# A state-space scan in half-channel slots: scan input in matmul memory, C rows spread by DMA, all state sums on TensorE

### What does this kernel compute?

```python
xz = x @ in_proj_w.T                                   # x: 8 x 512 x 256, layer-normalised
x_ssm, z = jnp.split(xz, 2, axis=-1)                   # 512 channels each
xc = silu(causal_conv(x_ssm, conv_w, 4 taps) + conv_b)
xp = xc @ x_proj_w.T                                   # 33 values per token
dt_r, Bv, Cv = xp[..., :1], xp[..., 1:17], xp[..., 17:]
dt = softplus(dt_r @ dt_proj_w.T + dt_proj_b)
dA = jnp.exp(dt[..., None] * -jnp.exp(A_log))          # 512 channels x 16 states
dBx = dt[..., None] * Bv[:, :, None, :] * xc[..., None]
h_t = dA_t * h_{t-1} + dBx_t                           # recurrence over the 512 tokens
y_t = sum over the 16 states of h_t * C_t
y = (y + xc * D) * silu(z) @ out_proj_w.T
```

### What was edited?

Each state's step becomes two slots of two channel blocks each: 32 slots a batch, first all 16 states of blocks 0 and 1, then those of blocks 2 and 3. VectorE writes the input product dBx into PSUM and the scan reads it from there; it weighs nothing any more. The state and dA have rings of four half-size buffers. The rows of C go to DRAM and come back by DMA, spread over all partitions, into `c_rows`; GpSimd alone multiplies the states with them. TensorE sums all states of all blocks through the identity, two slots later. A row of B is spread in one product, since the high and the low part of `xp` now lie on different partitions of one operand. The z projection moves to the start of the batch that uses it, and the gating and step sizes go by halves.

```diff
-        B_BANK, C_BANK, TAIL, HEAD = 4, 5, (6, 3), (7, 2)
-        FIRST_BANK = dict(xnT=(6, 7), x=(0, 1, 2, 3), conv=(4, 5, 6, 7), xp=(0,), dt=(1, 2, 3, 0), z=(6, 7, 6, 7))
+        HALF = CB // 2
+        SLOTS = 2 * NS
+        RING, GROUP = 4, 4
+        Y_BANK, DBX_BANK, B_BANK = 0, 2, 4
+        EVEN, ODD = (6, 7), (7, 6)
+        FIRST_BANK = dict(xnT=(6, 7), x=(0, 1, 2, 3), conv=(4, 5, 6, 7), xp=(0,), dt=(1, 2, 3, 0))
...
-        xp = sb("xp", [XP + 1, S])
-        xp_high, xp_low = ([sb(f"xp_{part}{n}", [XP, S], F32R) for n in range(2)] for part in ("high", "low"))
-        xc, zs, dt, du = ([sb(f"{name}{n}", [P, CB, S]) for n in range(2)] for name in ("xc", "zs", "dt", "du"))
-        dA, dBx, h = ([sb(f"{name}{n}", [P, CB, S]) for n in range(2)] for name in ("dA", "dBx", "state"))
-        OWN = CB // 2
-        c_copy = [sb(f"c_copy{n}", [P, S]) for n in range(2)]
-        y_part = [sb(f"y_part{n}", [P, CB - OWN, S]) for n in range(2)]
+        xp = sb("xp", [XPP + 1, S])
+        xp_parts = [sb(f"xp_parts{n}", [XPP, S], F32R) for n in range(2)]
+        xc, dt, du = ([sb(f"{name}{n}", [P, CB, S]) for n in range(2)] for name in ("xc", "dt", "du"))
+        zs = sb("zs", [P, CB, S])
+        yz = sb("yz", [P, CB, S])
+        c_rows = sb("c_rows", [P, NS, S])
+        dA, h = ([sb(f"{name}{n}", [P, HALF, S]) for n in range(RING)] for name in ("dA", "state"))
...
+        def half(v, f):
+            return v[:, f * HALF:(f + 1) * HALF, :]
...
+            def store_c(b):
+                sp.wait_ge(xp_done, b * 2 + 2)
+                sp.dma_start(d["c_rows"][bass.ds(b, 1)].rearrange("b n s -> n b s"), xp[1 + NS:1 + 2 * NS, :].unsqueeze(1)).then_inc(c_stored, 16)
+                sp.wait_ge(c_stored, b * 16 + 16)
+                sp.sem_inc(held, 1)
+            def load_c(b, q, weighed=None):
+                at = slice(q * GROUP, (q + 1) * GROUP)
+                rows = d["c_rows"][bass.ds(b, 1), at].rearrange("b n s -> b (n s)").partition_broadcast(P)
+                if weighed is not None:
+                    sp.wait_ge(hc_done, weighed)
+                sp.dma_start(c_rows[:, at, :].rearrange("p n s -> p (n s)").unsqueeze(1), rows).then_inc(c_loaded[q], 16)
...
             def turn(i, par, has_tail, has_head):
+                b, c = i + 1, i - 1
                 if has_head:
                     sp.wait_ge(ln_x.out_done, i * TT + TT)
-                    load_x(i + 1)
+                    load_x(b)
                 if has_tail:
-                    tail(i - 1)
+                    load_c(i, 3, i * SLOTS)
+                    residual(c)
+                if has_head:
+                    store_c(b)
+                    for q in range(3):
+                        load_c(b, q, i * SLOTS + NS + GROUP * (q + 1))
...
-            def weigh(i, n, par):
-                c, y = c_copy[n % 2][:, :].unsqueeze(1).to_broadcast([P, CB - OWN, S]), y_part[par]
-                state = h[n % 2][:, OWN:CB, :]
-                pool.wait_ge(scan_done, i * NS + n + 1)
-                pool.wait_ge(c_copied, i * NS + n + 1)
-                if n == 0:
-                    pool.tensor_tensor(y[:, :, :], state, c, ALU.mult).then_inc(y_part_done, 1)
-                else:
-                    pool.tensor_tensor(state, state, c, ALU.mult).then_inc(hc_part_done, 1)
-                    pool.wait_ge(hc_part_done, i * (NS - 1) + n)
-                    pool.wait_ge(y_part_done, i * NS + n)
-                    pool.tensor_tensor(y[:, :, :], y[:, :, :], state, ALU.add).then_inc(y_part_done, 1)
+                pool.tensor_tensor(half(yz, f), half(yz, f), half(zs, f), ALU.mult).then_inc(yz_done, 1)
+            def weigh(i, s):
+                n, state = s % NS, h[s % RING][:, :, :]
+                pool.wait_ge(scan_done, i * SLOTS + s + 1)
+                if s < NS and n % GROUP == 0:
+                    pool.wait_ge(c_loaded[n // GROUP], i * 16 + 16)
+                pool.tensor_tensor(state, state, c_rows[:, n, :].unsqueeze(1).to_broadcast([P, HALF, S]), ALU.mult).then_inc(hc_done, 1)
...
-            def spread(bank, r, par, done):
-                one = ident_r[0:XP, r:r + 1].to_broadcast([XP, P])
-                pe.matmul(ps[:, bank, :], one, xp_high[par][:, :], start=True, stop=False)
-                pe.matmul(ps[:, bank, :], one, xp_low[par][:, :], start=False, stop=True).then_inc(done, 1)
-            def spread_b(b, n, par, first=False):
-                if n == 0:
+            def spread_b(b, s, par, first=False):
+                row = 1 + s % NS
+                if s == 0:
                     pe.wait_ge(xp_low_done, b + 1)
                 if not first:
-                    pe.wait_ge(dBx_done, b * NS + n)
-                spread(B_BANK, 1 + n, par, b_psum)
-            def spread_c(b, n, par, first=False):
-                if not first:
-                    pe.wait_ge(hc_done, b * NS + n)
-                spread(C_BANK, 1 + NS + n, par, c_psum)
-            def sum_y(i, n, par, has_tail):
-                pe.wait_ge(hc_done, i * NS + n + 1)
-                if n == 0 and has_tail:
-                    pe.wait_ge(skip_done, i * CB)
-                for m in range(OWN):
-                    mm = pe.matmul(ps[:, m, :], ident[:, :], h[n % 2][:, m, :], start=(n == 0), stop=(n == NS - 1))
+                    pe.wait_ge(dBx_done, b * SLOTS + s - 1)
+                pe.matmul(ps[:, B_BANK + s % 2, :], pick[:, row:row + 1].to_broadcast([XPP, P]), xp_parts[par][:, :],
+                          start=True, stop=True).then_inc(b_psum, 1)
+            def sum_y(i, s, after_half):
+                n, f = s % NS, s // NS
+                pe.wait_ge(hc_done, i * SLOTS + s + 1)
+                if n == 0 and after_half:
+                    pe.wait_ge(skip_done, (i * CH + f) * HALF)
+                for m in range(HALF):
+                    mm = pe.matmul(ps[:, Y_BANK + m, :], ident[:, :], h[s % RING][:, m, :], start=(n == 0), stop=(n == NS - 1))
...
             def turn(i, par, has_tail, has_head):
                 b, c = i + 1, i - 1
-                for n in range(NS):
-                    if n + 2 < NS:
-                        spread_b(i, n + 2, par)
+                for s in range(SLOTS):
+                    if s + 2 < SLOTS:
+                        spread_b(i, s + 2, par)
                     elif has_head:
-                        spread_b(b, n + 2 - NS, 1 - par)
-                    if n + 1 < NS:
-                        spread_c(i, n + 1, par)
-                    elif has_head:
-                        spread_c(b, 0, 1 - par)
+                        spread_b(b, s + 2 - SLOTS, 1 - par)
+                    if s < CB:
+                        project_z(i, s, has_tail)
                     if has_head:
-                        if n in (3, 4):
-                            project_x(b, 2 * n - 6)
-                        elif n in (5, 6, 7, 8):
-                            convolve(b, n - 5)
-                        elif n == 9:
-                            project_xp(b, 1 - par)
-                        elif n == 10:
-                            project_dt(b, 0)
-                            project_dt(b, 1)
-                        elif n in (12, 13):
-                            project_z(b, n - 11)
-                    sum_y(i, n, par, has_tail)
-                    if has_head and n == 2:
-                        turn_input(b, False)
+                        if s == 5:
+                            turn_input(b)
+                        elif 10 <= s < 14:
+                            project_x(b, s - 10, has_tail)
+                        elif 14 <= s < 22:
+                            convolve(b, (s - 14) // 2, range(0, 2) if s % 2 == 0 else range(2, 4))
+                        elif s in (23, 24):
+                            project_xp(b, 1 - par, range(2 * (s - 23), 2 * (s - 22)))
+                        elif s in (26, 27):
+                            project_dt(b, 2 * s - 52)
+                            project_dt(b, 2 * s - 51)
                     if has_tail:
-                        if n in (1, 2):
-                            project_out(c, n - 1)
-                        elif n == 6:
-                            turn_x2(c)
-                        elif n in (8, 9):
-                            select(c, n - 8)
-                    if has_head:
-                        if n in (3, 4):
-                            project_x(b, 2 * n - 5)
-                        elif n == 10:
-                            project_dt(b, 2)
-                            project_dt(b, 3)
-                        elif n in (11, 13):
-                            project_z(b, 3 * (n - 11) // 2)
+                        if 6 <= s < 10:
+                            project_out(c, s - 6, b if has_head else None)
+                        elif s == 28:
+                            turn_x2(c, b if has_head else None)
+                        elif s in (29, 30):
+                            select(c, s - 29)
```

(267 more changed lines are left out.)

212 lines of the change are left out of this document (90 added, 122 removed).

### What does the profiler show before the change?

The page is one execution under the profiler, slowest core; times in us unless marked ns, Lnnn a source line. Parts: engine busy times, 40 slices in busy tenths (PEclk is TensorE's granted clock), DMA queues, the critical chain, the costliest instruction groups (busy, mean ns, idle before and its releaser), DMA issues. The chain is left out here.

```text
span 4358.8 us, 54031 instructions
## 1 busy us (share of the span) xinstructions
PE 3803.9 (87%) x15744; PEld 2541.1 (58%) x15744; DVE 3630.8 (83%) x4012; ACT 2029.6 (47%) x3761; POOL 2849.6 (65%) x2524
## 2 busy tenths in 40 slices
PE   6777867867765599999999999999999999999787
PEld 2233323323322377777777777777777777777676
DVE  5999999999998478877887887887888788778598
ACT  4544535535443244544444444444444444444433
POOL 2758668567594366766766766766766766766444
PEclk8877877877876799999999999999999999999898
DMA  1000000000000300100100100100100100000101
GB/s 39 0 10 15 24 5 19 24 5 19 15 5 20 131 13 12 41 14 10 41 14 10 41 14 10 41 14 10 41 14 10 41 14 10 20 14 15 31 29 44
DMA packets 48726, 97.83 MB, mean 22 GB/s; under 512 B 3570, under 2 KB 33138, under 8 KB 46228
## 3 DMA queue, kind: packets, MB, share of 16 engines
q1 hardware_dynamic: 47620, 92.94, 6.2%
q0 software_dynamic: 1040, 4.19, 0.2%
HBM read 80.34 MB, written 16.78 MB: 22 GB/s over the span
## 5 line engine op out<-in xcount | busy, mean ns | idle before, releaser
L702 DVE TENSOR_TENSOR_SCAN state<-dA,dBx 128x2048 f32<-128x2048 f32 x128 | 726.8, 5678 | 25.9 <-POOL y_part L289 21.3
L1234 ACT ACTIVATE prob<-ps_b,negmax 128x512 f32<-128x512 f32 x512 | 346.1, 687 | 652.3 <-DVE negmax L1353 652.3
L286 POOL TENSOR_TENSOR state<-state,c_copy 128x1024 f32<-128x1024 f32 x120 | 345.5, 2879 | 374.8 <-DVE state L702 374.8
L1347 DVE TENSOR_TENSOR vg<-ps_b,gates 128x1024 f32<-128x1024 f32 x256 | 313.5, 1224 | 253.1 <-PE ps_b L1072 241.1
L961 POOL TENSOR_TENSOR qk_full<-vg 128x512 f32<-128x512 f32 x256 | 329.0, 1285 | 253.3 <-DVE vg L1347 253.3
L549 ACT ACTIVATE dA<-dt,a_neg 128x511 f32<-128x511 f32 x512 | 326.9, 711 | 323.9 <-DVE state L702 323.7
L974 POOL TENSOR_TENSOR ogT_low<-prob,ogT_high 128x512 fp32r<-128x512 f32 x256 | 324.0, 1295 | 208.9 <-ACT ogT_high L1267 208.9
L372 PE MATMUL ps_a<-xp_high,ident_r 33*128 33x512 f32 x256 | 163.0, 637 | 332.6 <-DVE dBx L692 307.9
L1070 PE MATMUL ps_b<-ogT_high,wo_high 128*128 128x512 f32 x1024 | 413.2, 403 | 11.1 <-DVE ogT_low L1399 10.8
L1070 PE MATMUL ps_b<-wv_high,xT_high 128*128 128x512 f32 x1024 | 414.6, 405 | 0.0
L289 POOL TENSOR_TENSOR y_part<-y_part,state 128x1024 f32<-128x1024 f32 x120 | 403.4, 3362 | 9.4
(11 more groups left out here) (237 smaller groups left out, 9530.9 us busy)
## 6 DMA issues: line engine op xcount, KB each, us to landing
xT<-xT_scratch SPq DMA_DIRECT2D x65, 512.0 KB, 3.3
wv<-in_wv SPq DMA_DIRECT2D x8, 1024.0 KB, 4.9
wo<-in_wo SPq DMA_DIRECT2D x8, 1024.0 KB, 7.0
x_in<-in_x SPq DMA_DIRECT2D x8, 512.0 KB, 4.7
x_a<-in_x SPq DMA_DIRECT2D x8, 512.0 KB, 5.3
x_scratch<-x_a SPq DMA_DIRECT2D x8, 512.0 KB, 2.9
xT_scratch<-x2T SPq DMA_DIRECT2D x8, 512.0 KB, 2.6
scores_scratch<-sg SPq DMA_DIRECT2D x8, 512.0 KB, 3.5
```

The lines of the kernel that those rows point to most:

```text
L286: pool.tensor_tensor(state, state, c, ALU.mult).then_inc(hc_part_done, 1)
L702: dve.tensor_tensor_scan(h[n % 2][:, :, :].rearrange("p c s -> p (c s)"), dA[n % 2][:, :, :].rearrange("p c s -> p (c s)"), dBx[n % 2][:, ...
L1234: act.activation(prob[h][:, t, :], ps[:, score_bank(t) + h, :], ACT.Exp, bias=negmax[:, t, h:h + 1], accum_out=total[:, h, t:t + 1]).then_ ...
```

### What were the times without the change?

| | before |
|---|---|
| median of 3 runs | 4357.64 us (4356.65 to 4361.18) |
| profiled execution, its own time | 4360.78 us |
| span of the profile | 4358.8 us |
| busy: PE / DVE / ACT / POOL | 3803.9 / 3630.8 / 2029.6 / 2849.6 us |
| granted TensorE clock, mean of the span | 0.909 |
| last scan of stage A ends | about 1400 us |

### Faster or slower?

The kernel now needs 5.8% less time.

| | before | after |
|---|---|---|
| median | 4358.86 us (4356.65 to 4361.18) | 4105.24 us (4102.01 to 4106.41) |
| ratio to the kernel before | | 0.9418, 95% interval 0.9405 to 0.9432 |
| busy: PE / DVE / ACT / POOL, us | 3803.9 / 3630.8 / 2029.6 / 2849.6 | 3721.2 / 3348.8 / 1966.3 / 2666.7 |
| granted TensorE clock, mean of the span | 0.909 | 0.971 |

The change gains 253.6 us. GpSimd's subtraction of the low part of `xp` comes once a batch: it starts at 333.39 and 1017.67 us in the trace before, four batches apart, and at 297.43 and 1001.52 us in the trace after, five batches apart. A batch thus fell from 171.1 to 140.8 us, which makes 242 us over eight batches. The rest lies at the two ends of the first stage: the first scan starts at 56.2 us in place of 61.1, and from the end of the last scan to the end of the kernel it is 2951.1 us in place of 2958.5.

What follows compares the result with a forecast made beforehand. VectorE was taken to bound the first stage: 160 - 19 (weighing) - 20 (scans) + 5 (instructions) = 126 us a batch, about 133 with TensorE's clock and late B rows. Saving 27 x 8 = 216 us gave 4145 us, between 4090 and 4225.

Steps and rivals of the forecast that it cites:

- Scan and GpSimd exclude each other, and an input in matmul memory ends it: First stage: with one scan input in matmul memory, the scan should run at bare speed beside GpSimd, 4.20 instead of 5.68 us.
- VectorE is the limit before, so its weighing is worth 19.4 us a batch: First stage: VectorE, busy 157.6 of 160 us, sets the time; removing its weighing saves 154.8 / 8 = 19.4 us a batch.
- VectorE's list is nearly all of the time after, 126 us of 133 a batch: First stage after the change: VectorE needs 160 - 19 - 20 + 5 = 126 us of about 133 us a batch.
- TensorE at a clock near 0.9, with some late B rows, adds 7 us a batch to VectorE's 126: First stage: TensorE's added sums, at a clock near 0.9, and some late B rows make a batch about 133 us.
- A fuller TensorE gets a higher clock: First stage: clock was 0.61 where TensorE idled most, 0.77 where busier, so more work should raise it to near 0.9.
- The rival, a TensorE held at 0.61 and 4550 us: First stage: waits for weighed states hold the clock at 0.61, TensorE needs 184 us a batch, about 4550 us; slower: 0.05.
- 5 us a batch for twice as many dependent instructions: VectorE, first stage: twice as many instructions, each waiting for the one before, cost an estimated 0.15 us x 32 = 5 us.
- The saving of 27 us a batch: First stage: a batch falls from 160 to about 133 us, saving 27 x 8 = 216 us in all.
- 20 for the scans: VectorE, first stage: shorter scans save (5.68 - 4.20) x 16 = 24 us a batch at most, counted as 20.

### Why the prediction came out right, and where it was wrong

The forecast was 4145 us in a range of 4090 to 4225, faster with a chance of 0.93; the kernel took 4105.2 us in place of 4358.9. The main cause: before, the scan read both its inputs from SBUF and could not run beside a GpSimd operation, so scan and GpSimd took turns. In the last batch a state took 9.18 us, 4.8 for GpSimd's two operations and then 4.3 for the scan, and VectorE's other work for the state lay beside the 4.8. With one input in matmul memory the two overlap, and a state costs VectorE's own 7.5 us. With only that operand put back into SBUF the changed kernel took 4339.0 us: 233.8 of the 253.6 us hang on it. With GpSimd's weighing left out as well it took 4109.2 us, so it is the meeting of the two that costs, not the place of the operand.

- **Scan and GpSimd exclude each other, and an input in matmul memory ends it: right.** The scan of 1024 elements takes 2286 ns on average beside a working GpSimd, and GpSimd's product 2364 ns; before, its product averaged 2879 and its addition 3362 ns. For the scan this agrees with the Trainium skill, "SBUF — State Buffer", section "Who interferes with whom": a VectorE instruction with two SBUF inputs contends with a GpSimd instruction that reads SBUF, and one with at most one SBUF input does not, outside the 2-port perf modes. Some small operations with one SBUF input were held up here all the same, as shown at the end; in which mode they ran no run here shows.
- **VectorE is the limit before, so its weighing is worth 19.4 us a batch: wrong step.** With that weighing alone left out of the kernel before, the time was 4326.7 us, 32 less and not 155. VectorE's busy row of 157.6 in 160 us counted the time that it stood inside a scan waiting for GpSimd: a scan averaged 5.68 us and took 4.42 with GpSimd idle. The sum came out all the same, because it took that standing time off too, and then what is left is VectorE's real list. The savings are not separate ones: the weighing off VectorE alone brought 32 us, everything but the moved operand (the weighing included) 20 us, and the whole change 254 us. The move of the operand without the rest was not tried, as the kernel before has no free matmul memory for it.
- **VectorE's list is nearly all of the time after, 126 us of 133 a batch: right in kind.** With a product of 128x512 added to each slot on VectorE the time rose by 137 us, to 4242.0.
- **TensorE at a clock near 0.9, with some late B rows, adds 7 us a batch to VectorE's 126: wrong.** TensorE was granted 0.94 to 0.97 in the steady batches, and its doubled sums cost nothing: with half of them left out the time was 4104.5 us, the same, although the clock fell to 0.87. Its waits fit behind VectorE's slots.
- **A fuller TensorE gets a higher clock: the higher clock came, the reason given for it is not shown.** In the same 160 us the clock was 0.77 with 118 us busy before and 0.94 with 134.5 after. But it was 0.87 with 116 us busy with half of the sums, and 0.92 with 116 us busy with the operand back in SBUF. TensorE's busy time in a stretch does not settle its clock; what does stays open. The time does not hang on it: the kernel with the operand in SBUF, at 0.92 in that stretch, took 4339.0 us, and the one with half of the sums, at 0.87, took 4104.5. The rival, a TensorE held at 0.61 and 4550 us, did not come.
- **5 us a batch for twice as many dependent instructions: too small.** A state's scan and product were 4.42 + 2.26 = 6.68 us undisturbed before and are two slots of 3.74 = 7.48 us now: 0.8 us x 16 = 13 us a batch. The scan of half the size takes 2.29, not 2.21, and about 0.1 us passes at each of the two handovers of a slot.
- **The saving of 27 us a batch: near the measured 30.3, in part by luck.** It was 19.4 for the weighing and 20 for the scans, less 5 for the instructions and 7 for TensorE. Measured, 20.2 us come from scans at 4.42 in place of 5.68, but 13 us go to the instructions and none to TensorE: 19.4 + 20.2 - 13 = 26.6. So a term 8 us too small and one 7 us too large cancelled. The other 4 us a batch were in no term: VectorE's operations in the first stage apart from scans, input products and weighing took 205.0 us before and 172.3 after, nearly all of the difference in tiny operations of the norms that no longer wait for GpSimd. A batch was taken as 160 us and was 171.1, which drops out of this difference.

### What carries over to other kernels?

An engine's busy row can contain waiting: compare the duration of one instruction with the shortest of its kind before calling its engine the limit, and add up the partner's operations with it, for the sum of the two may be the step. Where VectorE and GpSimd must both work all the time, give VectorE's long operations an input in matmul memory. Work that lies inside the partner's turn is worth little until the turns are gone (32 of 155 us here), and nearly its full price after (137 us for added products that were busy for 176), so a change that brings under 1% with the turns in place can bring 6% without them.

### What did the runs show of the hardware?

- A GpSimd operation caught by the scan stands still for nearly the whole of it and then goes on: the addition of 2.36 us lasted 6.37, longer by 4.0, beside a scan of 4.2. It never stretched in part: of the 240 multiplications and additions of the states in rows L286 and L289 of the kernel before, 45 took 6.3 to 6.5 us and the others 2.3 to 2.4.
- Even tiny VectorE operations stand in line: the products of 128x4 with two SBUF inputs in the norm of `x` averaged 1736 ns before, where their like take 160.
- So do some with one SBUF input, after the change too. This one, 0.17 us with GpSimd idle, ends at 523.20, with GpSimd's product at 523.17; its like averaged 1.0 to 1.2 us in the three norms of the kernel after:

```profile
520.81 2.36 POOL L320 TENSOR_TENSOR state<-state,c_rows 128x1024 f32<-128x1024 f32 x1 [3.31 <-DVE state L720]
...
522.00 1.20 DVE L98 TENSOR_SCALAR ln_m_stepb<-ln_m_varb 128x4 f32<-128x4 f32 x1
```

- Writing the input product to matmul memory and not to SBUF costs 7 ns in 1229 (1222 in SBUF), and the scan that reads it from there takes 2286 ns against the 2.28 to 2.29 us of an undisturbed scan from SBUF.
- Eight batches of C rows, 32 transfers of 1024 KB spread over all partitions, landed in 4.7 us each (median) beside the scans, and no engine's wait in the two steady batches looked at (480 to 770 us) was for them.
